# A four-layer graph network: distinct table rows in padding records, four buffers for the two-layer rows, and VectorE clears in the attention

### What does this kernel compute?

```python
# layer 0, attention: 4 heads of 32
a = einsum('ehd,ehd->eh', q[src], k[dst]) / sqrt(32)
ex = exp(a - segment_max(a, dst)[dst])
agg = segment_sum(v[src] * ex / segment_sum(ex, dst)[dst], dst)    # then a gate, a norm, a prelu
# layer 1, relations, in both directions: mean over each type of x @ weight[type], plus x @ self_weight
agg = segment_sum(xw[et_all, src_all], et_all * n + dst_all)
out = sum(agg * deg_inv, over the 8 types) + x @ self_weight
# layer 2: sums over edges, then two layers of weights with a norm over all nodes between
agg = segment_sum(x[dst] + edge_attr @ W_edge + b_edge, src)       # with self loops
h1 = agg @ W1 + b1
out = relu(gamma * (h1 - h1.mean(0)) * rsqrt(var(h1) + eps) + beta) @ W2 + b2
# layer 3: sums over edges the other way
out = relu(segment_sum(x[src] @ W + b + edge_attr_6 @ We + be, dst))
```

### What was edited?

It has three parts. A blank record names row p + 128 t, where p is its partition and t its place in a block of 16 tiles (eight times that in the relation table), in place of row 0. In gine_end the hidden rows have four buffers in place of two; piece j comes back into buffer (j + 2) mod 4, the first two fetches are issued while the first loop still stores, and later ones run four pieces ahead. In the attention the three clears move from GpSimd to VectorE, and the queue loads the first block of records ahead of the keys and no longer waits for the clears. Semaphores of some stages are also merged into shared ones, whose counts run on; that part of the diff is left out.

```diff
@@ sort_edges, gpsimd
             for i, s in enumerate(SIDES):
                 e.memset(blank[s][:, :, :], 0.0).then_inc(s_blank, 1)
-                e.wait_ge(s_blank, 2 * i + 1)
+                e.wait_ge(s_blank, 4 * i + 1)
                 e.memset(blank[s][:, :, LOC:LOC + 1], -1.0).then_inc(s_blank, 1)
+                e.iota(blank[s][:, :, IDX:IDX + 1].bitcast(I32), [[P, BT], [0, 1]], base=0, channel_multiplier=1).then_inc(s_blank, 1)
+                e.iota(blank[s][:, :, IDX8:IDX8 + 1].bitcast(I32), [[P * R, BT], [0, 1]], base=0, channel_multiplier=R).then_inc(s_blank, 1)
...
@@ attention_pass, sync, gpsimd and vector
-            e.wait_ge(s_clear, 3)
-            e.dma_start(keys[:, 0:W, :], k.kept[:, :, 0:F]).then_inc(s_keys, 16)
             for c in range(BLOCKS):
...
                 st.load(e, c)
+                if c == 0:
+                    e.dma_start(keys[:, 0:W, :], k.kept[:, :, 0:F]).then_inc(s_keys, 16)
...
         def gpsimd(e):
-            e.memset(top[:, :, :], NONE).then_inc(s_clear, 1)
-            e.memset(k.acc_flat[:, :], 0.0).then_inc(s_clear, 1)
-            e.memset(keys[:, W, :], 0.0).then_inc(s_clear, 1)
...
         def vector(e):
             at = {}
+            e.memset(keys[:, W, :], 0.0).then_inc(s_clear, 1)
+            e.memset(top[:, :, :], NONE).then_inc(s_clear, 1)
+            e.memset(k.acc_flat[:, :], 0.0).then_inc(s_clear, 1)
             e.wait_ge(s_clear, 3)
...
@@ gine_end
-        hid = sb("hid", [P, 2, 2, G4 * P])
+        hid = sb("hid", [P, 4, 2, G4 * P])
+        slot = lambda j: (j + 2) % 4
...
+            def fetch(j):
+                w0, n = WIN4[j]
+                if j >= 4:
+                    e.wait_ge(s_warm, 2 * (j - 3))
+                e.dma_start(hid[:, slot(j), :, 0:n * P], k.hidden[:, :, w0 * P:(w0 + n) * P]).then_inc(k.s_rows_in[slot(j)], 16)
+
             for j, (w0, n) in enumerate(WIN4):
                 e.wait_ge(s_hid, 2 * (j + 1))
                 e.dma_start(k.hidden[:, :, w0 * P:(w0 + n) * P], hid[:, j % 2, :, 0:n * P]).then_inc(s_keep[j % 2], 16)
+                if 4 <= j < 6:
+                    e.wait_ge(s_keep[j % 2], 16 * (j // 2))
+                    fetch(j - 4)
...
-            fetch(0)
-            fetch(1)
+            fetch(2)
+            fetch(3)
             for j, (w0, n) in enumerate(WIN4):
-                if j + 2 < fours_n:
-                    fetch(j + 2)
+                if j + 4 < fours_n:
+                    fetch(j + 4)
                 e.wait_ge(k.s_h, first(j) + n)
-                e.dma_start(rows[:, w0:w0 + n, :], h[:, j % 2, 0:n, :]).then_inc(s_out[j % 2], 16)
+                e.dma_start(rows[:, w0:w0 + n, :], h[:, j % 2, 0:n, :]).then_inc(k.s_rows_out[j % 2], 16)
```

More of the change, by code:

```diff
@@ L136, in build_program @@
         k.s_one = k.sem("s_one")
+        k.s_tr, k.s_ht, k.s_mm = k.sem("s_tr"), k.sem("s_ht"), k.sem("s_mm")
+        k.s_rows_in, k.s_rows_out = ([k.sem(f"s_rows_{n}{i}") for i in range(m)] for n, m in (("in", 4), ("out", 2)))
         k.ones_made = 0
@@ L303, in sort_edges @@
         s_x = [k.sem(f"s_x{i}") for i in range(2)]
-        s_ht, s_tr, s_mm, s_qv, s_kept = (k.sem(f"s_{n}") for n in ("ht", "tr", "mm", "qv", "kept"))
+        s_qv, s_kept = k.sem("s_qv"), k.sem("s_kept")
         s_kstore = [k.sem(f"s_kstore{i}") for i in range(4)]
@@ L493, in vector @@
                 s = w % 4
-                e.wait_ge(s_mm, w + 1)
+                e.wait_ge(k.s_mm, w + 1)
                 if w >= 4:
@@ L545, in tensor @@
                 if w >= 2:
-                    e.wait_ge(s_ht, w - 1)
-                e.transpose(k.psum[b][:, 0:P], h[:, b, :], k.ident[:, :]).then_inc(s_tr, 1)
+                    e.wait_ge(k.s_ht, w - 1)
+                e.transpose(k.psum[b][:, 0:P], h[:, b, :], k.ident[:, :]).then_inc(k.s_tr, 1)
                 bank = k.psum[2 + s]
@@ L553, in tensor @@
                     e.wait_ge(s_kept, w - 3)
-                e.wait_ge(s_ht, w + 1)
+                e.wait_ge(k.s_ht, w + 1)
                 e.matmul(bank[:, :], ht[:, b, :], w4[:, :, :].rearrange("p a f -> p (a f)"), start=True, stop=False)
-                e.matmul(bank[:, :], k.ones[0:1, :], b4[:, :, :].rearrange("p a f -> p (a f)"), start=False, stop=True).then_inc(s_mm, 1)
+                e.matmul(bank[:, :], k.ones[0:1, :], b4[:, :, :].rearrange("p a f -> p (a f)"), start=False, stop=True).then_inc(k.s_mm, 1)
                 for j, four in enumerate(fours(w)):
@@ L592, in scalar @@
                 if w >= 2:
-                    e.wait_ge(s_tr, w - 1)
+                    e.wait_ge(k.s_tr, w - 1)
                 e.activation(h[:, b, :], xin[:, c % 2, i, :], ACT.Relu, bias=moments[:, c % 2, i, 0:1],
@@ L596, in scalar @@
                 if w >= 2:
-                    e.wait_ge(s_mm, w - 1)
-                e.wait_ge(s_tr, w + 1)
-                e.copy(ht[:, b, :], k.psum[b][:, 0:P]).then_inc(s_ht, 1)
+                    e.wait_ge(k.s_mm, w - 1)
+                e.wait_ge(k.s_tr, w + 1)
+                e.copy(ht[:, b, :], k.psum[b][:, 0:P]).then_inc(k.s_ht, 1)
                 bank = k.psum[2 + s]
@@ L652, in sync @@
             for i, s in enumerate(SIDES):
-                e.wait_ge(s_blank, 2 * i + 2)
+                e.wait_ge(s_blank, 4 * i + 4)
                 for b in range(BLOCKS):
@@ L891, in tensor @@
             e.wait_ge(s_keys, 16)
+            e.wait_ge(s_clear, 1)
             def spreads(g, half):
@@ L1089, in attention_to_relation @@
         s_skip = [k.sem(f"s_r_skip{i}") for i in range(2)]
-        s_tr, s_ht, s_mm, s_lo, s_hi, s_own = (k.sem(f"s_r_{n}") for n in ("tr", "ht", "mm", "lo", "hi", "own"))
+        s_lo, s_hi, s_own = (k.sem(f"s_r_{n}") for n in ("lo", "hi", "own"))
         every = lambda name, n: row_of(a[name]).to_broadcast([P, n])
@@ L1202, in vector @@
                     norm_rows((w + 2) // C7)
-                e.wait_ge(s_mm, w + 1)
+                e.wait_ge(k.s_mm, W + w + 1)
                 if w >= 4:
@@ L1222, in rows_of @@
                 if w >= 2:
-                    e.wait_ge(s_tr, w - 1)
+                    e.wait_ge(k.s_tr, W + w - 1)
                 e.activation(h[:, b, :], k.x[:, w, :], ACT.Relu, bias=moments[:, c % 2, i, 0:1],
@@ L1228, in turned @@
                 if w >= 2:
-                    e.wait_ge(s_mm, w - 1)
-                e.wait_ge(s_tr, w + 1)
-                e.copy(ht[:, w % 2, :], k.psum[w % 2][:, 0:P]).then_inc(s_ht, 1)
+                    e.wait_ge(k.s_mm, W + w - 1)
+                e.wait_ge(k.s_tr, W + w + 1)
+                e.copy(ht[:, w % 2, :], k.psum[w % 2][:, 0:P]).then_inc(k.s_ht, 1)
             part = 0
@@ L1266, in turn @@
                 if w >= 2:
-                    e.wait_ge(s_ht, w - 1)
-                e.transpose(k.psum[w % 2][:, 0:P], h[:, w % 2, :], k.ident[:, :]).then_inc(s_tr, 1)
+                    e.wait_ge(k.s_ht, W + w - 1)
+                e.transpose(k.psum[w % 2][:, 0:P], h[:, w % 2, :], k.ident[:, :]).then_inc(k.s_tr, 1)
             turn(0)
@@ L1276, in tensor @@
                     e.wait_ge(s_rest, 32)
-                e.wait_ge(s_ht, w + 1)
+                e.wait_ge(k.s_ht, W + w + 1)
                 if w >= 2:
@@ L1285, in tensor @@
                     e.wait_ge(s_own, w - 1)
-                e.matmul(k.psum[6 + b][:, 0:F], ht[:, b, :], ws[:, :], start=True, stop=True).then_inc(s_mm, 1)
+                e.matmul(k.psum[6 + b][:, 0:F], ht[:, b, :], ws[:, :], start=True, stop=True).then_inc(k.s_mm, 1)
         def gpsimd(e):
@@ L1574, in sum_pass @@
         f0, bias0 = (0, 0) if gine else (len(WIN4), len(WIN4))
-        pars = 16 * 5 * (1 if gine else 2)
+        pars = 16 * 5 * (1 if gine else 3)
         def beside(g, step):
@@ L1715, in gine_end @@
         h, stats, moments = sb("h", [P, 2, G4, F]), sb("stats", [P, 2, G4, 6]), sb("moments", [P, 2, G4, 2])
-        names = ("par", "hp", "hid", "stat", "bn", "dev", "warm", "mlp", "x")
-        s_par, s_hp, s_hid, s_stat, s_bn, s_dev, s_warm, s_mlp, s_x = (k.sem(f"s_e_{n}") for n in names)
-        s_keep, s_back, s_out = ([k.sem(f"s_e_{n}{i}") for i in range(2)] for n in ("keep", "back", "out"))
+        names = ("hp", "hid", "stat", "bn", "dev", "warm", "mlp", "x")
+        s_hp, s_hid, s_stat, s_bn, s_dev, s_warm, s_mlp, s_x = (k.sem(f"s_e_{n}") for n in names)
+        s_keep = [k.sem(f"s_e_keep{i}") for i in range(2)]
         rows = k.table_h.rearrange("(w p) f -> p w f", p=P)
@@ L1724, in sync @@
         def sync(e):
-            e.dma_start(w1[:, :], a["L2_gnn_W1"]).then_inc(s_par, 16)
+            e.dma_start(w1[:, :], a["L2_gnn_W1"]).then_inc(k.s_par, 16)
             with k.nc.allow_non_contiguous_dma(reason="three vectors of 256"):
                 for i, n in enumerate(("b1", "gamma", "beta")):
-                    e.dma_start(cols[:, i, :], column(a[f"L2_gnn_{n}"], P)).then_inc(s_par, 16)
-            e.dma_start(w2[:, :, :], a["L2_gnn_W2"].rearrange("(c p) f -> p c f", p=P)).then_inc(s_par, 16)
```

(44 more changed lines are left out.)

### What does the profiler show before the change?

The page is one execution under the profiler, slowest core; times in us unless marked ns, Lnnn a source line. Parts: engine busy times, 40 slices in busy tenths (PEclk is TensorE's granted clock), DMA queues, the critical chain, the costliest instruction groups (busy, mean ns, idle before and its releaser), DMA issues. The chain is left out here.

```text
span 15518.0 us, 209727 instructions
## 1 busy us (share of the span) xinstructions
PE 8862.3 (57%) x56575; PEld 6820.2 (44%) x56575; DVE 9808.6 (63%) x34143; ACT 2733.4 (18%) x7107; POOL 11205.7 (72%) x11475
## 2 busy tenths in 40 slices
PE   7766547777777775655555455554344444444444
PEld 2222216666666664344444444444333333333333
DVE  8977657877887787866666677776433333333333
ACT  0011114444444443311111111111000001100000
POOL 3777777777777776677777777776677774477775
PEclk9966669999999998855555555555555555555555
DMA  2011122222222223322222322223222224222224
GB/s 82 11 43 52 50 58 69 69 69 69 69 69 69 69 68 86 136 65 58 58 58 57 56 62 62 62 61 56 69 60 59 60 60 84 75 60 59 60 60 79
DMA packets 682779, 1001.12 MB, mean 65 GB/s; under 512 B 233065, under 2 KB 474850, under 8 KB 681506
## 3 DMA queue, kind: packets, MB, share of 16 engines
q0 software_dynamic: 392896, 680.65, 18.9%
q1 hardware_dynamic: 288738, 307.05, 6.4%
HBM read 801.59 MB, written 185.28 MB: 64 GB/s over the span
## 5 line engine op out<-in xcount | busy, mean ns | idle before, releaser
L1672 DVE TENSOR_TENSOR acc<-banks,acc 128x128 f32 x3328 | 970.0, 291 | 2774.0 <-PE banks L1630 2411.6
L748 POOL DMA_INDIRECT far_sum_dst<-table_h,recs_sum_dst x1664 | 1596.1, 959 | 695.0 <-issue 506.5
L635 POOL DMA_INDIRECT rec_dst<-stage_dst_sort,row_dst_sort x1563 | 1565.4, 1002 | 695.2 <-issue 475.6
L748 POOL DMA_INDIRECT far_sum_src<-table_h,recs_sum_src x1664 | 1625.7, 977 | 598.2 <-issue 506.5
L748 POOL DMA_INDIRECT far_att<-table_qv,recs_att x1664 | 1631.2, 980 | 528.7 <-issue 506.2
L748 POOL DMA_INDIRECT far_rel_dst<-table_xw,recs_rel_dst x1664 | 1580.0, 950 | 558.7 <-issue 506.5
L748 POOL DMA_INDIRECT far_rel_src<-table_xw,recs_rel_src x1664 | 1582.7, 951 | 536.9 <-issue 506.8
L1485 DVE TENSOR_TENSOR acc<-banks,acc 128x128 f32 x3328 | 970.0, 291 | 1228.7 <-PE banks L1411 1114.3
L1630 PE MATMUL banks<-far_sum_src,hot_sum_src 128*128 128x128 f32 x3328 | 847.2, 436 | 1305.9 <-DVE hot_sum_src L1663 840.0
L1630 PE MATMUL banks<-far_sum_dst,hot_sum_dst 128*128 128x128 f32 x3328 | 848.0, 436 | 1217.7 <-DVE hot_sum_dst L1663 928.5
L849 POOL DMA_INDIRECT rec_src<-moved_att,row_src x1248 | 1250.8, 1002 | 380.4 <-issue 380.4
(11 more groups left out here) (317 smaller groups left out, 21414.5 us busy)
## 6 DMA issues: line engine op xcount, KB each, us to landing
table_xw<-xw_rel_tables SPq DMA_DIRECT2D x98, 512.0 KB, 2.7
far_att<-table_qv,recs_att POOLq DMA_INDIRECT x1664
far_rel_dst<-table_xw,recs_rel_dst POOLq DMA_INDIRECT x1664
far_rel_src<-table_xw,recs_rel_src POOLq DMA_INDIRECT x1664
far_sum_src<-table_h,recs_sum_src POOLq DMA_INDIRECT x1664
far_sum_dst<-table_h,recs_sum_dst POOLq DMA_INDIRECT x1664
rec_dst<-stage_dst_sort,row_dst_sort POOLq DMA_INDIRECT x1563
rec_src<-moved_att,row_src POOLq DMA_INDIRECT x1248
```

The lines of the kernel that those rows point to most:

```text
L635: e.indirect_dma_start(out=flat_dst, out_offset=bass.IndirectOffsetOnAxis(ap=row["dst"][:, c + i:c + i + 1], axis=0), in_=stage["dst"][:, ...
L748: e.indirect_dma_start(out=self.far[:, g % RING, t, :], out_offset=None, in_=table, in_offset=bass.IndirectOffsetOnAxis(ap=index, axis=0)) ...
L1672: e.tensor_tensor(acc[:, bass.ds(at[t], 1), :], sums[g0 % 4][:, t:t + 1, :], acc[:, bass.ds(at[t], 1), :], ALU.add).then_inc(k.s_sum, 1)
```

### What were the times without the change?

| | before |
|---|---|
| median of 3 runs | 15529.13 us |
| the profiled execution, its time | 15519.78 us |
| its span in the profile | 15518.0 us |
| GpSimd (POOL) busy | 11205.7 us (72%) |
| VectorE (DVE) busy | 9808.6 us (63%) |
| TensorE (PE) busy | 8862.3 us (57%) |
| ScalarE (ACT) busy | 2733.4 us (18%) |
| gathers, 1664 in each of five passes | 944 to 960 ns each (median) |
| attention pass, first to last gather | 2309.0 to 6073.5 us |
| relations by destination, the same | 6611.6 to 8697.6 us |
| relations by source | 8728.6 to 10817.1 us |
| sums by source | 10909.5 to 13040.6 us |
| sums by destination | 13327.5 to 15429.6 us |

### Faster or slower?

The edit saved 1.3% of the run time.

The changed kernel took 15316.99 us (median of 4 runs, 15309.91 to 15341.73) beside 15526.38 us for the kernel before (4 runs): a ratio of 0.9868, with a 95% interval of 0.9854 to 0.9882. It is 209 us faster.

What follows compares the result with a forecast made beforehand. The prediction took GpSimd's issuing to bound all five passes, leaving gains at pass ends, in gine_end and at the attention's start. Its terms, 76 + 93 + 14 = 183 us, gave 15346 us, between 15300 and 15395.

Steps and rivals of the forecast that it cites:

- The ends of the passes: Ends of two relation and two sum passes: distinct padding rows remove the DMA backlog, some 19 us each, 76 in all.
- The sign: DMA engines in a pass: 0.24 busy at 64 GB/s mid-pass, 0.96 to 0.98 at 36 to 39 GB/s at its end.
- gine_end: Its second loop: fetching four ahead cuts rounds from 7.84 to some 4.0 us, 88 us, plus 5 from first fetches.
- The attention's start: GpSimd starts gathering at once, but after four gathers waits for records queued behind the keys; gain 14 us.
- The rival: All gathers: scattered padding rows make issuing 2.5% dearer, 266 us over 8320 gathers, about 15612 us; chance of slower 0.02.

### Why was the prediction right?

The forecast was 15346 us, within 15300 to 15395, and the kernel took 15316.99 us, 209 us less than before. The main causes are two of nearly equal size. gine_end's second loop no longer waits for its hidden rows, some 90 us: with four buffers but each fetch at its old place behind the store, the kernel took 15401.5 us, 89 us more than with two buffers and the early place (15312.7 us). And the four passes behind the attention lost, in their tails (from the last gather to what follows), the backlog of reads at one row, some 80 us: with row 0 in the blank records again, and all else as changed, it took 15394.0 us, 81 us more than those 15312.7 us and 77 more than the changed kernel.

**The ends of the passes: forecast 76 us, measured 78.** The step was that the DMA engines, 0.96 to 0.98 busy for some 20 us after GpSimd's last gather, would cost no more than ordinary ones once each blank record names a row of its own. In the traces the four tails shrank by 20.4, 19.5, 18.7 and 19.1 us (the third is the difference between the changed kernel with and without row 0, since gine_end lies in the same gap). The sign had been the pair of numbers, not the busy share alone: 0.24 at 64 GB/s in the middle of a pass and 0.98 at 39 GB/s at its end.

**gine_end: forecast 93 us, measured about 97** (the 115.3 us of its gap less a tail of 18.7). The step that ScalarE's wait for the hidden rows, 4.7 us a round, is removed by an earlier fetch was right: those waits were 98.5 us in all before, and are gone. That the sum came so near is in part luck, since its terms were off in both directions.

- The forecast took 3.84 us a round from 23 rounds, of 7.84 us before and 4.0 after. It was 22 rounds, 7.56 us before in the mean (7.84 was one of the longest) and 3.05 after: 4.5 us a round, some 99 us.
- The 4.0 us had TensorE's 3.78 us as its bound. That was TensorE's time at a granted clock of 0.50, or 1.2 GHz, at which it stood in that round between waits of 4 us. Without the waits the records show 1.00, the full 2.4 GHz; the same 16 matmuls take 2.05 us, and ScalarE is the bound: 0.19 + 1.50 + 1.63 us of work in a round of 3.05 (these overlap a little).
- The forecast had 5 us for the first two fetches during the first loop. From the last gather to the loop's first activation 84.2 us pass with them, and 83.0 in the kernel with two buffers, which has none. With them that activation waits for the statistics in place of the rows, which made its wait shorter by 0.74 us and no more, since the chain of small instructions that ends the statistics takes nearly as long as the fetch.
- The forecast put the gain down to fetching four ahead, as the diff does. With two buffers and each fetch issued when its buffer is free, the kernel took 15312.7 us, no more than the changed one. What counts is that the fetch no longer stands behind a store that waits for the results of the round before.

**The attention's start: forecast 14 us, measured 14.6** in the profiled pair. That GpSimd would start at once but wait again after four gathers, since the records to be moved still stand behind the keys, is what the trace shows: a wait of 21.9 us became 6.4, and a new one of 16.4 us came. The first gather is 32.0 us earlier, and 32.0 - 16.4 = 15.6 us of that should reach the end of the pass. That the pair shows almost the forecast is luck all the same: over all eight profiled kernels the last gather came 18 us earlier in the mean with the new start than with the old, with single pairs from -2 to 33 us.

**What the sum left out: 24 us.** The terms made 183 us, the traces differ by 209.8. Most of the difference is that the two relation and two sum passes themselves took 8383.5 us in place of 8407.6, where the forecast had held their length for fixed. No run shows it to be a gain of the change: the eight profiled kernels had these passes at 8378 to 8445 us, and three that differ from the changed kernel in other places, with the same distinct rows, were at 8402, 8409 and 8445. The length goes with the gathers that GpSimd issues slowly, which the last section takes up. One thing stays open: the distinct rows put alone into the kernel before saved 112 us (interval 78 to 130), 36 more than its tails, while row 0 put back into the changed kernel cost 81, only 2 more than its tails.

**The rival** was that scattered padding rows make every gather dearer to issue, for 15612 us. The median gather of these four passes took 944 ns before and after.

### What carries over to other kernels?

Read the DMA engines' busy share and their GB/s together: many reads of one row show as a high share at a low rate, and padding that names one place can hold up the end of a pass, here by some 20 us in each of four, when no other work is left to cover it. Where a fetch and a store share one queue, ask what the store waits for before adding buffers: the place of the fetch in the queue was worth 89 us here, and the second pair of buffers some 3 us of a trace that the times don't show. Work moved off the bound engine at the start of a stage pays only up to the next transfer that stands in the same queue behind a large one: here the first gather came 32.0 us earlier, and 16.4 of them went into a new wait.

### What did the hardware show that I had not expected?

**One row read by everyone.** With row 0 in all blank tiles the 16 DMA engines were 0.92 to 0.94 busy at 40 to 41 GB/s in the last tiles of the sum passes. With one row for each tile and 16 in turn they were 0.61 to 0.64 busy at 52 GB/s, with distinct rows 0.17 at 52 GB/s. Per byte that is about 7 times and 3.6 times the engine time of distinct rows (0.93/40 and 0.62/52 against 0.17/52). Where in the memory it is spent the runs don't show.

**Gathers that take longer beside a VectorE comparison.** Most gathers of the relation and sum passes take 940 to 947 ns to issue, some up to 1.48 us. The sums by source in the changed kernel show how (GpSimd and VectorE; start, duration):

```profile
10960.93 0.68 DVE L1672 TENSOR_TENSOR hot_sum_src<-col,recs_sum_src 128x512 f32<-128x512 f32 x1
10961.04 1.39 POOL L755 DMA_INDIRECT far_sum_src<-table_h,recs_sum_src  x1 [0.30 <-issue]
...
10966.20 0.68 DVE L1672 TENSOR_TENSOR hot_sum_src<-col,recs_sum_src 128x512 f32<-128x512 f32 x1
10966.48 1.22 POOL L755 DMA_INDIRECT far_sum_src<-table_h,recs_sum_src  x1 [0.31 <-issue]
...
10971.52 0.68 DVE L1672 TENSOR_TENSOR hot_sum_src<-col,recs_sum_src 128x512 f32<-128x512 f32 x1
10971.75 1.26 POOL L755 DMA_INDIRECT far_sum_src<-table_h,recs_sum_src  x1 [0.30 <-issue]
```

These three gathers begin 0.11 to 0.28 us into the comparison that builds the 0/1 matrix, and are longer than 0.94 us by 0.28 to 0.45 us. Counted over that pass, all 151 gathers above 1 us overlap such a comparison, by 0.48 us in the mean; of the 1513 others 311 do, by 0.12 us in the mean over all 1513. It is the same in this pass of the other seven profiled kernels, with 143 to 215 long gathers, all at a comparison. The addition to the window, of which one input lies in PSUM, does not do this: 17 of the 151 long gathers overlap one, and 832 of the others. How many gathers meet a comparison came out differently from one profiled kernel to the next: the time that gathers took above their usual length varied by 50 us over four passes (127.9 - 77.7, with 12 us of a slower median taken off). That it is the phase in which the two engines run past each other that decides this is a reading of the timeline; no run moved the phase on purpose. The Trainium skill, in "SBUF — State Buffer", section "Who interferes with whom", states that a VectorE instruction with two inputs in SBUF contends with a GpSimd instruction that reads SBUF, and one with at most one such input, outside the perf modes that use two ports, does not. The trace agrees, with 151 of 151 long gathers at the comparison (two inputs in SBUF) and 17 of 151 at the addition.

**The clear takes as long on either engine.** The 128x13860 clear took 11.6 us on GpSimd before and 11.6 us (11608 ns) on VectorE after. It cost nothing on VectorE, which after the clear waited another 11.56 us for TensorE.
